# Narrow attention: counting semaphores, another order of steps, and transposes as products with the identity

**Profile.** The page is one execution under the profiler, slowest core; times in us unless marked ns, Lnnn a source line. Parts: engine busy times, 40 slices in busy tenths (PEclk is TensorE's granted clock), DMA queues, the critical chain, the costliest instruction groups (busy, mean ns, idle before and its releaser), DMA issues. The chain is left out here.

```text
span 908.3 us, 14657 instructions
## 1 busy us (share of the span) xinstructions
PE 755.4 (83%) x4650; PEld 628.6 (69%) x4650; DVE 579.6 (64%) x1490; ACT 419.6 (46%) x1279; POOL 400.3 (44%) x374
## 2 busy tenths in 40 slices
PE   5888479999899999996569999676647999996765
PEld 3566369999689998874457887354446888884754
DVE  6555566444599998884646776577745466666545
ACT  3655034445355555552135775486503456653211
POOL 6542221221276644432123775777432278874000
PEclk9555679999999999998879999656677999998668
DMA  6000001111000000000014442000010222200000
GB/s 250 2 1 1 24 12 48 35 35 47 1 1 1 2 6 1 1 1 0 7 30 136 137 142 95 0 2 1 1 34 25 83 93 71 77 29 0 1 0 24
DMA packets 14279, 33.13 MB, mean 36 GB/s; under 512 B 1744, under 2 KB 5864, under 8 KB 13952
## 3 DMA queue, kind: packets, MB, share of 16 engines
q1 hardware_dynamic: 14208, 32.26, 10.6%
HBM read 31.63 MB, written 0.62 MB: 36 GB/s over the span
## 5 line engine op out<-in xcount | busy, mean ns | idle before, releaser
L1227 PE MATMUL banks<-input_hi,weights_in_lo 128*128 128x512 f32 x296 | 126.1, 426 | 27.3 <-PEq L1505 14.1
L1227 PE MATMUL banks<-input_lo,weights_in_hi 128*128 128x512 f32 x296 | 121.3, 410 | 0.0
L1227 PE MATMUL banks<-input_hi,weights_in_hi 128*128 128x512 f32 x296 | 120.4, 407 | 0.0
L998 ACT ACTIVATE probabilities<-banks,neg_max 128x128 f32<-128x128 f32 x256 | 89.8, 376 | 55.4 <-ACTq L995 55.4
L1227 PEld LDWEIGHTS banks<-weights_out,hidden 128*128 128x128 f32 x864 | 100.5, 192 | 3.1 <-DVE hidden L2277 1.0
L1227 PE MATMUL banks<-weights_out,hidden 128*128 128x128 f32 x864 | 101.3, 275 | 0.7 <-ACT att_feat L1146 0.7
L1093 ACT ACTIVATE hidden<-banks,cols 128x512 f32<-128x512 f32 x80 | 54.6, 688 | 79.3 <-ACTq L1091 79.2
L696 POOL TENSOR_TENSOR rstd<-var_eps,neg_half 128x4 f32<-128x4 f32 x24 | 25.0, 1043 | 143.7 <-POOLq L695 132.4
L1227 PEld LDWEIGHTS banks<-input_hi,weights_in_lo 128*128 128x128 f32 x296 | 59.1, 200 | 41.9 <-issue 29.8
L821 POOL TENSOR_TENSOR hidden<-hidden,scratch 128x512 f32<-128x512 f32 x48 | 61.9, 1291 | 19.5 <-ACT hidden L1112 17.1
L1295 PE MATMUL banks<-identity,probabilities 128*128 128x128 f32 x256 | 58.1, 399 | 14.6 <-PEq L1293 14.5
(11 more groups left out here) (269 smaller groups left out, 1842.7 us busy)
## 6 DMA issues: line engine op xcount, KB each, us to landing
scratch<-cw_rows SPq DMA_DIRECT2D x19, 512.0 KB, 3.9
weights_out<-w_in SPq DMA_DIRECT2D x17, 256.0 KB, 3.0
weights_in<-w_in SPq DMA_DIRECT2D x8, 512.0 KB, 3.4
weights_in<-w_in SPq DMA_DIRECT2D x9, 256.0 KB, 3.1
weights_in<-w_in SPq DMA_DIRECT2D x16, 128.0 KB, 2.2
weights_out<-w_in SPq DMA_DIRECT2D x16, 128.0 KB, 2.2
wq<-w1q_in SPq DMA_DIRECT2D x1, 1024.0 KB, 4.7
wo<-w1o_in SPq DMA_DIRECT2D x1, 1024.0 KB, 6.8
```

The costliest lines, as they stand in the source:

```text
L998: act.activation(prob[:, n // 2 % 2, h, :], b8(n % 3)[:, i, :], ACT.Exp, bias=neg_max8[:, n % 4, i:i + 1], accum_out=z[:, n // 2 % 2, h:h ...
L1227: return pe.matmul(o, l, rh, start=start, stop=stop, **kw)
```

**Timings so far.**

- median of three runs: 912.75 us
- profiled execution, its own time: 910.07 us
- span of its trace: 908.3 us
- mean granted TensorE clock: 0.855
- TensorE busy: 755.4 us (83%)
- VectorE busy: 579.6 us (64%)
- ScalarE busy: 419.6 us (46%)
- GpSimd busy: 400.3 us (44%)

**Computes.**

```python
# both: q = split(x_norm @ Wq.T + bq), k, v = split(ctx @ W.T + b), 16 heads of 8 features
scores = softmax(einsum('bhqd,bhkd->bhqk', q, k) / sqrt(8))
# layer 2 only: keep the 115 of 128 keys with the largest column sums, per batch and head
col_sum = sum(scores, axis=2)
_, idx = top_k(col_sum, int(128 * 0.9))
mask = zeros((B, H, S)).at[..., idx].set(1.0)
scores = scores * mask[:, :, None, :]
out = einsum('bhqk,bhkd->bhqd', scores, v)
x = x + concat(out) @ Wo.T + bo
```

**Change tried.** The change has four parts. Semaphores of the narrow attention only count up, one per use and per attention, and waits name the count; the waits of an engine for its own writes, whose only use was to hand on a token, go. In the plain attention every transpose, the eight of each turn and the one of the inverse sums, becomes an ordinary product with the identity. On TensorE the plain value step stands ahead of the turn instead of behind it, and VectorE scales the outputs one step earlier. In the pruned attention the third and fourth group use bank 2 for the ranks and masks and bank 3 for the outputs, where the first two use bank 7; VectorE's stages have another order; the output projection writes banks 4 and 5 instead of 2 and 3.

```diff
@@ TensorE @@
 def turn(it, n):
-    pe.wait_ge(probs_ready, 1)
-    pe.sem_inc(probs_ready, -1)
-    if n == 0:
-        pe.wait_ge(queries_ready, 2 * prune + 2)
-    for part, done in ((0, probsT_done), (1, probsT_done_b)):
-        pe.wait_ge(turn_free[part], 1)
-        pe.sem_inc(turn_free[part], -1)
+    if prune:
+        pe.wait_ge(probs_ready, n + 1)
+    else:
+        pe.wait_ge(exps_done[prune], 8 * (n + 1))
+    if n == 0:
+        pe.wait_ge(queries_ready, 2 * prune + 2)
+    else:
+        pe.wait_ge(first_copied[prune], n)
+    for part, done in ((0, first_turned), (1, second_turned)):
+        if part == 1:
+            second_free(n)
         for i in range(4):
-            t = pe.transpose(b4(6 + part)[:, i, :],
-                             prob[:, n // 2 % 2, 8 * (n % 2) + 4 * part + i, :], ident[:, :])
-        t.then_inc(done, 1)
+            source = prob[:, n // 2 % 2, 8 * (n % 2) + 4 * part + i, :]
+            if prune:
+                t = pe.transpose(b4(6 + part)[:, i, :], source, ident[:, :])
+            else:
+                t = mm(b4(6 + part)[:, i, :], source, ident[:, :])
+        t.then_inc(done[prune], 1)
...
 def values(it, n):
-    pe.wait_ge(probsT_ready, 2)
...
+    pe.wait_ge(inverse_wide_ready, n + 1)
+    pe.wait_ge(v_ready[prune], n // 2 + 1)
+    pe.wait_ge(second_copied[prune], n + 1)
     at = n // 2 % 2
-    pe.transpose(bank[7][:, 256:256 + P],
-                 r_wide[:, at, :, :].rearrange("p h d -> p (h d)"), ident[:, :])
-    head_outputs(bank[7][:, 0:P], v_wide, probT_all[0], at).then_inc(out_done, 1)
+    mm(bank[7][:, 256:256 + P], r_wide[:, at, :, :].rearrange("p h d -> p (h d)"), ident[:, :])
+    head_outputs(bank[7][:, 0:P], v_wide, probT_all[0], at).then_inc(out_done[prune], 1)
+
+def rank_bank(g):
+    return bank[7] if g < 2 else bank[2]
+
+def out_bank(g):
+    return bank[7] if g < 2 else bank[3]
...
     else:
         pipelined(pe, [(scores, range(UNITS), 0), (rest_queries, (0,), 0),
-                       (turn, range(UNITS), 2), (values, range(1, UNITS, 2), 3)], UNITS, 1, lambda: None)
+                       (values, range(1, UNITS, 2), 3), (turn, range(UNITS), 2)],
+                  UNITS, 1, lambda: None)
@@ VectorE @@
     if prune:
-        pipelined(dve, [(inverse_sums, range(UNITS), 2), (keep_values, last, 7), (copy_out, last, 8),
-                        (column_sums, range(UNITS), 4),
-                        (lambda it, n: copy_part(n, 1, probsT_done_b), range(UNITS), 3),
-                        (maxima, range(UNITS), 0), (rest_queries, (0,), 0), (rank, last, 5)],
-                  UNITS, 1, st.close)
+        pipelined(dve, [(pad, (0,), 0), (inverse_sums, range(UNITS), 2), (rank, last[2:3], 6),
+                        (keep_values, last, 7),
+                        (copy_out, last[:2], 8), (copy_second, range(UNITS), 3),
+                        (column_sums, range(UNITS), 4), (copy_out, last[2:], 8),
+                        (maxima, range(UNITS), 0), (rest_queries, (0,), 0), (rank, last[:2], 5),
+                        (rank, last[3:], 5)], UNITS, 1, st.close)
     else:
-        pipelined(dve, [(inverse_sums, range(UNITS), 2), (scale_out, range(1, UNITS, 2), 4),
-                        (maxima, range(UNITS), 0), (rest_queries, (0,), 0),
-                        (copy_both, range(UNITS), 2)],
-                  UNITS, 1, st.close)
+        pipelined(dve, [(inverse_sums, range(UNITS), 2), (maxima, range(UNITS), 0),
+                        (rest_queries, (0,), 0), (scale_out, range(1, UNITS, 2), 3),
+                        (copy_both, range(UNITS), 2)], UNITS, 1, st.close)
```

More of the change, by code:

```diff
@@ L288, in build @@
         values_copied = sem("values_copied")
[L289 to L292, removed]
+        qk_ready = [sem("qk_ready_plain"), sem("qk_ready_pruned")]
+        scores_done = [sem("scores_done_plain"), sem("scores_done_pruned")]
+        neg_max_ready = [sem("neg_max_ready_plain"), sem("neg_max_ready_pruned")]
+        exps_done = [sem("exps_done_plain"), sem("exps_done_pruned")]
+        inverse_ready = [sem("inverse_ready_plain"), sem("inverse_ready_pruned")]
         probs_ready = sem("probs_ready")
-        probsT_done = sem("probsT_done")
-        probsT_done_b = sem("probsT_done_b")
         inverse_wide_ready = sem("inverse_wide_ready")
-        probsT_ready = sem("probsT_ready")
-        out_done = sem("out_done")
-        out_free = sem("out_free")
+        first_turned = [sem("first_turned_plain"), sem("first_turned_pruned")]
+        second_turned = [sem("second_turned_plain"), sem("second_turned_pruned")]
+        first_copied = [sem("first_copied_plain"), sem("first_copied_pruned")]
+        second_copied = [sem("second_copied_plain"), sem("second_copied_pruned")]
+        v_ready = [sem("v_ready_plain"), sem("v_ready_pruned")]
+        out_done = [sem("out_done_plain"), sem("out_done_pruned")]
+        out_copied = [sem("out_copied_plain"), sem("out_copied_pruned")]
         colsum_ready = sem("colsum_ready")
         ranked_done = sem("ranked_done")
+        ranked_read = sem("ranked_read")
         kept_ready = sem("kept_ready")
@@ L716, in spread_queries_keys @@
                     pool.tensor_tensor(q_b_lo[:, at, :], qT[:, tok], q_b_hi[:, at, :],
-                                       ALU.subtract).then_inc(st.sem, st.one())
-                    pool.wait_ge(st.sem, st.n)
-                    pool.sem_inc(qk_ready, 1)
+                                       ALU.subtract).then_inc(qk_ready[prune], 1)
                 def spread_values(it, n):
-                    pool.wait_ge(v_free, 1)
-                    pool.sem_inc(v_free, -1)
                     if n % 8 == 0:
                         pool.wait_ge(values_copied, 2 * prune + n // 8 + 1)
+                    if prune and n >= 4:
+                        pool.wait_ge(v_kept_ready, n // 4)
+                    elif n >= 4:
+                        pool.wait_ge(out_done[prune], n // 2 - 1)
                     four = [P, 4, 4, 32]
@@ L752, in add_bias @@
                         .then_inc(x_bias_ready, 1)
-                for sub in range(2):
-                    pool.sem_inc(qk_free, 1)
-                    pool.sem_inc(v_free, 1)
                 batches = range(0, UNITS, 2)
@@ L999, in exps @@
                                        bias=neg_max8[:, n % 4, i:i + 1],
[L1000 to L1005, removed]
+                                       accum_out=z[:, n // 2 % 2, h:h + 1]).then_inc(exps_done[prune], 1)
                 def copy_first(it, n):
-                    act.wait_ge(probsT_done, 1)
-                    act.sem_inc(probsT_done, -1)
+                    act.wait_ge(first_turned[prune], n + 1)
                     h = 8 * (n % 2)
                     act.activation(probT_all[n // 4 % 2][:, n // 2 % 2, h:h + 4, :], b4(6), ACT.Copy)\
[L1012 to L1015, removed]
+                        .then_inc(first_copied[prune], 1)
                 if prune:
@@ L1271, in scores @@
                         pe.wait_ge(values_copied, 2 * prune + 2)
+                    if n >= 3:
+                        pe.wait_ge(exps_done[prune], 8 * (n - 2))
                     if n % 2 == 0:
[L1273 to L1276, removed]
+                        pe.wait_ge(qk_ready[prune], n // 2 + 1)
                     at = n // 2 % 2
@@ L1283, in scores, with second_free @@
                                    start=left is q_b_lo, stop=right is k_mask_hi and left is q_b_hi)
-                    m.then_inc(scores_done, 1)
-                def turn(it, n):
-                    pe.wait_ge(probs_ready, 1)
-                    pe.sem_inc(probs_ready, -1)
+                    m.then_inc(scores_done[prune], 1)
+                def second_free(n):
                     if n == 0:
                         pe.wait_ge(queries_ready, 2 * prune + 2)
-                    for part, done in ((0, probsT_done), (1, probsT_done_b)):
-                        pe.wait_ge(turn_free[part], 1)
-                        pe.sem_inc(turn_free[part], -1)
-                        for i in range(4):
-                            t = pe.transpose(b4(6 + part)[:, i, :],
-                                             prob[:, n // 2 % 2, 8 * (n % 2) + 4 * part + i, :], ident[:, :])
-                        t.then_inc(done, 1)
+                    elif not prune and n % 2 == 0:
+                        pe.wait_ge(out_copied[prune], n // 2)
+                    elif prune and 6 <= n < 14 and n % 4 == 2:
+                        pe.wait_ge(ranked_read, n // 4)
+                    elif prune and 6 <= n < 14 and n % 4 == 3:
+                        pe.wait_ge(v_kept_ready, n // 4)
+                    elif prune and n >= 8 and n % 4 == 0:
+                        pe.wait_ge(out_copied[prune], n // 4 - 1)
+                    else:
+                        pe.wait_ge(second_copied[prune], n)
@@ new lines, in turn @@
+                def turn(it, n):
+                    if prune:
```

(116 more changed lines are left out.)

60 lines of the change are left out of this document (11 added, 49 removed).

**Estimate beforehand.** TensorE was taken to bound the plain attention, busy 8.77 of 10 us at half clock. Gains of about 16 (plain stage), 1 (output projection) and 4 us (pruned) took 912.75 less 21 to about 892 us, range 880 to 905.

**Effect.** The kernel now needs 2.5% less time.

The kernel after takes 887.41 us (887.22 to 891.47), against 911.48 us for the kernel before on the same chip. The ratio, estimated over all these runs, is 0.9746, with a 95% interval of 0.9711 to 0.9781 (the two medians alone give 0.9736). The profiled execution has a span of 885.5 us and a mean granted clock of 0.886 (before: 908.3 us and 0.855).

What follows compares the result with a forecast made beforehand.

Steps and rivals of the forecast that it cites:

- The step that failed: Plain attention: the gate counts transposes less than products, so products raise the clock to 2.4 GHz for most of the stage.
- The pair at full clock: Plain attention: a pair of units at 2.4 GHz costs 8.0 us, gaps of some 0.9 included, instead of 10.5.
- The gain of the stage: Plain attention: 2.5 us saved in each of 6.5 pairs not yet at full clock, about 16 us.
- The output projection behind it: Output projection after the plain attention: may gain 1 us more.
- The gap of the order: Plain attention: moving the value step ahead of the turn closes its 1.23 us wait, about 1 us per pair.
- The pruned attention: Pruned attention: half clock stays; last column sum no longer waits behind an output copy, ranks get their own bank; 4 us.
- The forecast on the other side: Plain attention: clock stays at 0.50 with products, turns take about 3.8 us, kernel near 930 us; chance of slower 0.10.

**Why the prediction was right, and for the wrong reason.**

**The main cause.** The gain comes mostly from the plain attention, where TensorE's granted clock (the share of full speed it is given) rose from 0.50 to 1.00 and its waits went: the stage took 65.9 instead of 85.4 us, 19.5 of the 22.8 us by which the traces differ (5.9 are in the pruned attention). Before, the value step waited 1.23 us in every pair of units for VectorE's copies, the clock was 0.50 from about 23 to 91.5 us, and a pair took 10.5 us; after, the steady pairs have no wait, the clock is 1.00 from 27.8 us on, and a pair takes 7.20 us.

Here a pair is two units of eight heads, one batch; a turn is the eight transposes of a unit (as products, sixteen instructions); the value step multiplies a pair's turned probabilities with the values. Runs with parts of the change show which part does what. Two parts raise the clock, each without the other. Products alone (old order, old semaphores) brought 1.00 near 29.6 us, the new order alone (transposes, old semaphores) near 31.4 us. These times are from one trace each; the mean clock of the whole program agrees, 0.874 to 0.890 in all ten runs with products alone and 0.855 to 0.866 in the ten with the order alone, against 0.841 to 0.855 in the kernel before beside them. The counting semaphores did not: without the other two the clock stayed at 0.50 from 21 to 92.8 us. But without the counting semaphores the higher clock is mostly lost in waits, 1.7 us per pair with products alone and 2.1 to 2.4 us with the order alone, and those kernels took 910.56 us (kernel before beside it: 912.63) and 909.18 us (915.60), 0.4% and 0.6% less. The counting semaphores and the pruned part, without order and products, brought 1.7% (898.08 against 915.60 us), and order and semaphores together, with the transposes put back, 4.0% (875.13 against 912.63 us).

So the products are enough to raise the clock, but the kernel does not need them: with transposes put back and all else kept the clock also reached 1.00, and the kernel took 875.13 us instead of 887.41 (ratios to the kernel before of 0.9599, interval 0.9566 to 0.9633, and 0.9746, interval 0.9711 to 0.9781). Of these 12 us, 8.3 lie in the plain stage (65.9 against 57.6 us). The rest lies where both kernels have the same code, and is not shown to be the products' cost.

**The step that failed.** The prediction said that the gate, which sets the clock, counts transposes less than products and that the clock would rise for that reason. What the runs show in its place is that the clock rises with transposes too, once TensorE is kept at work. With true transposes, the new order and counting semaphores the clock rose from 0.50 at about 30.5 us, after 10.2 us in which TensorE had no wait, and stayed at 1.00 until the stage ended. With each transpose issued twice, so that TensorE had about as much to do as with the products, it was 1.00 in all windows of the stage, though 3.9 us of a pair of 6.98 were turns, and the kernel took 880.78 us in its one run. The kernel before shows it as well: near 91.5 us its clock rose in the middle of a turn, with transposes alone and one wait of 0.37 us in the 4 us ahead of it:

```profile
87.21 1.97 PE L1295 MATMUL banks<-identity,probabilities 128*128 128x128 f32 x8
89.55 2.04 PE L1295 MATMUL banks<-identity,probabilities 128*128 128x128 f32 x8 [0.37 <-PEq L1293]
92.74 0.30 PE L1320 MATMUL banks<-identity,inverse_sums_wide 128*128 128x128 f32 x1 [1.15 <-PEq L1318]
```

The Trainium skill, in "TensorE: Matmul & The Clock Gate", section "Part 4: PE-mode transpose", says that the full clock does not engage for transpose mode, as it doesn't count as busy in the same way. The measurements differ, and decide for this kernel: with the transposes put back a turn of eight takes 1.10 us in a stage at 1.00, where it takes 1.97 us at 0.50. A small difference in how the two are counted is not excluded: the clock returned after 6.8 us of unbroken work at 0.50 in the kernel after and with products alone, after 10.2 us with the transposes put back, but also after 10.2 us at the later fall with products alone.

**What products do in fact.** A product with the identity is two instructions where the transpose is one, and takes 2.05 us for eight against 1.09 at the same full clock. So products fill TensorE's time. In the old order and with counting semaphores, transposes left a wait of 0.88 us in each pair and the clock stayed at 0.50 (stage of 80.9 us), while with products in the same order it was 1.00 (68.2 us). That they raise the clock by filling and not by their kind fits all runs but is not shown: transposes issued twice in the old order were not run. In either case they are a detour: once the order is right the same clock comes without them, and the stage takes 57.6 instead of 65.9 us.

**The pair at full clock.** Two turns of 1.95, two scores of 0.9, values of 1.08 and 0.3, and gaps of 0.9 were put at 8.0 us; it measured 7.20. The gaps were the term that was too large: in the steady pairs TensorE waits for nothing; a turn took 2.05 instead of 1.95. The gain of the stage was put at 16 us and is 19.5. The output projection behind it was given 1 us and took 2.05 instead of 3.75 us.

**The gap of the order.** Closing it was put at about 1 us per pair at full clock; with the value step put back behind the turn and the products kept, a pair takes 8.1 us, 0.9 more. It was right as a price per pair, but the kernel was no slower for it (887.68 us): its clock did not fall at the start of the stage in the traced run, and the stage took 2.3 us more. What the prediction missed is that with transposes the order decides the clock: with counting semaphores the pairs ran at 0.50 in the old order and at 1.00 in the new one.

**The pruned attention.** 4 us were predicted, for a last column sum that no longer waits behind an output copy and for ranks with a bank of their own, and 5.9 came, with a mean clock of 0.61, where it was 0.60 before: the gain is no clock effect. The last column sum started 4.7 us after its last copy before, and the last two sums now follow the copy at once. The five kernels with the new pruned code took 94.4 to 97.0 us there, the three with the old code 101.8 to 103.8, so the gain belongs to that code and not to the plain stage; its split among banks, order and semaphores was not tried.

**The range.** 892 us with 880 to 905 held the measured 887.41 us. That it did is in part luck: the clock rose, but the reason given for it does not hold, and the sizes offset each other (19.5 instead of 16 us in the plain stage, 5.9 instead of 4 in the pruned one, and 3.0 given back in stages with the same code). The forecast on the other side, a clock of 0.50 with products and near 930 us, did not come.

**What to carry to other kernels.**

When TensorE is at half clock in a stage that seems full, look for the one short wait that recurs in each round, and remove it before paying for more work: with 0.88 us of wait in each pair of 10.13 us the clock was 0.50 for some 70 us, and the order without that wait brought 1.00. Changes that came in together must be run apart: here the kernel was 12 us faster without the products, the part that was to bring the gain. A clock that has risen must also be fed: without the counting semaphores the new order alone kept waits of 2.1 to 2.4 us per pair and gained only 0.6%.

**What the runs showed of the hardware.**

Transpose mode did not keep TensorE's clock down in this kernel: 1.00 with 8 or with 16 transposes per turn, 0.50 with 8 and a wait of 0.88 or 1.23 us in each pair. At full clock waits of 0.69 us per 6.20 us pair and of 0.88 per 8.1 went with 1.00 throughout; with waits of 1.71 per 8.95 and of 2.1 to 2.4 per 8.2 to 9.0 the clock fell from time to time. The Trainium skill, "TensorE: Matmul & The Clock Gate", section "A second HAM failure mode: psum-queue depth-cycling", tells of a kernel whose short idle stretches between groups of matmuls make the clock oscillate. The trace of the new order alone, with the old semaphores, agrees: the eight transposes of a turn take 2.22 and 1.10 us in turn in the same stage.

When the clock returns is not fixed by the code of a stage: in the feed-forward stage that starts near 440 us, the kernel after was at 0.50 from 445 to 453 us, where the kernel before was at 0.93 to 1.00 from 463 us on in the same work. The stretch between the bias products of the feed-forward stages of layers 0 and 1 took 271.2 us (201.5 to 472.7), against 267.3 before (223.2 to 490.5), so 3.9 us were given back there; other stretches won 2.7 of it back. Differences of that size between single traces, in stages with the same code, are not shown to be an effect of the change.
